# Three small loads at the end of the DMA queue instead of near its head, in a two-layer graph kernel

**Trace summary.** The page is one execution under the profiler, slowest core; times in us unless marked ns, Lnnn a source line. Parts: engine busy times, 40 slices in busy tenths (PEclk is TensorE's granted clock), DMA queues, the critical chain, the costliest instruction groups (busy, mean ns, idle before and its releaser), DMA issues.

```text
span 184.0 us, 2770 instructions; the slowest of 8 cores (181.7 to 184.0 us)
## 1 busy us (share of the span) xinstructions
PE 167.7 (91%) x888; PEld 142.3 (77%) x888; DVE 135.6 (74%) x362; ACT 82.2 (45%) x162; POOL 59.9 (33%) x61
## 2 busy tenths in 40 slices
PE   6963997996789499999999999999999999999993
PEld 6953786775669478887888888989888989988883
DVE  1819799999999999898992451664558768787643
ACT  2439485958706735655313115541134651325410
POOL 1219489995928975001930010110000002000000
PEclk9998799998799969999999999999999999999999
DMA  6598693000000000000000000000000001031014
GB/s 136 154 321 300 231 227 119 0 2 0 0 4 2 0 0 2 4 0 0 0 0 4 0 0 0 0 5 0 2 0 4 0 0 57 0 118 59 0 57 171
DMA packets 5614, 9.09 MB, mean 49 GB/s; under 512 B 864, under 2 KB 1632, under 8 KB 5600
## 3 DMA queue, kind: packets, MB, share of 16 engines
q1 hardware_dynamic: 5600, 8.92, 15.6%
HBM read 6.82 MB, written 2.10 MB: 48 GB/s over the span
## 4 chain that ended last, share of the span: by engine, by line
PE 68%; DVE 20%; DMA 5%; issue 4%; SPq 2%; DVEq 0%
PE bank L663 18%; PE bank L665 18%; PE bank L664 17%; DMA x_res<-x_dram 5%; PE bank L773 4%; PE bank L774 4%; DVE p_f L1070 4%; DVE p_lo L959 3%; DVE bn L991 2%; PE bank L786 2%; DVE x_res L1100 2%; PE bank L738 1%; DVE ha_lo L959 1%; DVE v_lo L959 1%; DVE v_row L1061 1%
## 5 line engine op out<-in xcount | busy, mean ns | idle before, releaser
L1111 DVE SCALAR_TENSOR_TENSOR z_lo<-z_hi,bank 128x512 fp32r<-128x512 f32 x16 | 10.6, 682 | 10.9 <-ACT z_hi L475 10.8
L991 DVE BATCH_NORM_STATS2 bn<-x_res 128x6 f32<-128x512 f32 x16 | 10.7, 685 | 7.8 <-DMA x_res<-x_dram 7.7
L475 ACT ACTIVATE z_hi<-bank 128x512 fp32r<-128x512 f32 x16 | 9.1, 598 | 16.0 <-PE bank L665 9.9
L277 POOL TENSOR_TENSOR rstd<-var,minus_half 128x2 f32<-128x2 f32 x7 | 5.1, 729 | 33.6 <-DVE var L1001 33.6
L1070 DVE TENSOR_SCALAR p_f<-v_row,col_b,col_a 128x512 f32<-128x512 f32 x16 | 15.8, 1026 | 0.1
L773 PE MATMUL bank<-z_hi 128*128 128x256 f32 x64 | 15.8, 286 | 0.0
L663 PE MATMUL bank<-wov_hi,ht_hi 128*128 128x512 f32 x32 | 13.5, 423 | 2.4 <-DVE ht_lo L959 2.4
L315 POOL TENSOR_TENSOR r_norm<-sq_lm,minus_half 128x2 f32<-128x2 f32 x4 | 2.7, 692 | 39.7 <-DVE sq_lm L1129 39.7
L774 PE MATMUL bank<-z_hi,z_lo 128*128 128x256 f32 x64 | 15.6, 282 | 0.0
L959 DVE TENSOR_TENSOR p_lo<-p_f,p_hi 128x512 fp32r<-128x512 f32 x12 | 14.2, 1202 | 0.2 <-issue 0.2
L663 PE MATMUL bank<-p_hi,ha_hi 128*128 128x512 f32 x32 | 13.2, 412 | 1.2 <-DVE p_lo L959 1.2
(11 more groups left out here) (146 smaller groups left out, 480.1 us busy)
## 6 DMA issues: line engine op xcount, KB each, us to landing
x_res<-x_dram SPq DMA_DIRECT2D x8, 256.0 KB, 5.0
out_dram<-x_res SPq DMA_DIRECT2D x7, 256.0 KB, 2.1
x_res<-w_o_t_dram SPq DMA_DIRECT2D x2, 512.0 KB, 7.0
k_both<-w_v_dram SPq DMA_DIRECT2D x2, 512.0 KB, 8.8
h<-w_lang_t_dram SPq DMA_DIRECT2D x2, 512.0 KB, 8.0
k_both<-w_grav_t_dram SPq DMA_DIRECT2D x2, 512.0 KB, 6.1
y<-adj_ext_dram SPq DMA_DIRECT2D x1, 258.0 KB, 4.9
adjz<-adj_dram SPq DMA_DIRECT2D x1, 256.0 KB, 8.6
```

The source lines that it names most:

```text
L277: pool.tensor_tensor(rstd[:, layer, n], var[:, layer, n], minus_half[:], ALU.pow).then_inc(s_rstd[layer], 1)
L475: act.activation(z_hi[:, e], z_bank[kind, i, e][:], ACT.Copy, scale=0.5).then_inc(s_zhi[kind], 1)
L991: dve.bn_stats(bn[:, layer, n, t], x_res[:, n, t]).then_inc(s_bn[layer], 1)
L1111: dve.scalar_tensor_tensor(out=z_lo[:, e], in0=z_hi[:, e].bitcast(fp32), scalar=-2.0, in1=z_bank[kind, i, e][:], op0=ALU.mult, op1=ALU.add ...
```

**Starting point.**

| | us |
|---|---|
| time, median of 3 runs (lowest, highest) | 185.54 (185.37, 185.84) |
| span of the profiled execution, slowest core (all cores) | 184.0 (181.7 to 184.0) |
| TensorE busy | 167.7 (91%) |
| VectorE busy | 135.6 (74%) |
| ScalarE busy | 82.2 (45%) |
| GpSimd busy | 59.9 (33%) |
| issue to landing, bias / gate / sigma | 4.6 / 6.6 / 7.0 |
| first use of the bias; start of the gate math on VectorE | 44.8; 94.3 |

**Reference program.**

```python
h = jnp.maximum(_layernorm(x), 0.0)                     # x is (32, 256, 512)
# layer 0
q = einsum('c,bcn->bn', wq, h); k = einsum('c,bcn->bn', wk, h)
scores = q[:, None, :] + k[:, :, None]
att = softmax(where(scores > 0, scores, 0.01 * scores))
agg = einsum('bcn,bmn->bcm', h, att)
x = x + relu(einsum('oc,bcm->bom', adj, agg) + bm[None, :, None])
# layer 1, h again from x
z_l, z_g, v = h @ W_lang.T, h @ W_grav.T, h @ W_V.T
A_l = relu(zn zn^T) * not_eye                           # zn: rows of z_l, normalised
A_g = exp(-d2(z_g) / (2 * sigma * sigma)) * not_eye     # sigma = exp(log_sigma)
K = w_l * rownorm(A_l * adj) + (1 - w_l) * rownorm(A_g * adj)   # w_l = sigmoid(gate_logit)
x = x + (K @ v) @ W_O.T
```

**Modification.** The load of the bias and the two loads of scalars are issued after the last load of weights, ahead of the first store, where they were fourth and behind the first half of W_O. The two exponentials stand in ScalarE's order behind `columns(2)`, where they were between the copies of W_V and W_O.

```diff
@@ SyncE's order
             load_x(0, 0)
             load_x(0, 1)
             load_ae()
-            load_bm()
             load_weight(O, 0)
-            load_scalars()
             load_weight(V, 0)
             load_x(1, 0)
             load_weight(V, 1)
...
             load_x(3, 0)
             load_x(2, 1)
             load_weight(GRAV, 1)
+            load_bm()
+            load_scalars()
             store(0, 0)
             store(0, 1)
             store(1, 0)
@@ ScalarE's order
             ha_high(0, 0)
             ha_high(0, 1)
             weight_high(V, 3)
-            gate_exps()
             weight_high(O, 2)
             weight_high(O, 3)
             ha_high(0, 2)
@@
             ha_high(2, 2)
             ha_high(2, 3)
             columns(2)
+            gate_exps()
             h2_make(0)
             rz_rows(1)
             ha_high(3, 0)
```

**Outcome.** Change in run time: -0.61%.

The changed kernel took 184.74 us (median of 9 runs, 183.98 to 185.21) beside 185.84 us for the kernel before (9 runs, 185.29 to 187.01): a ratio of 0.9939, 95% interval 0.9911 to 0.9967. It is faster, by 0.3 to 0.6%. Some runs fall into a slower state, and the ratios with their intervals leave those out where the medians count them, so that a ratio can differ a little from the quotient of two medians.

A forecast was written before the change was run, and what follows sets the result against it. The prediction took in-order VectorE, held by graph 1's load until 13.26 us, as the bound: -1.5 us at the load, +0.2 for exponentials, +0.1 for arrival differences gave -1.2 us, thus 184.3 us, range 182.7 to 185.9.

The forecast's parts named there:

- where the start is held: Before 24 us: in-order VectorE waits for graph 1's load until 13.26 us; VectorE and TensorE follow that load nearly without gap.
- what the three loads cost: Head of SyncE: removing three issues, 0.51 + 0.99 us, saves 1.50 us; their small packets leave the queues too, unpriced.
- the load of graph 1 and that of W_V land 1.5 us earlier: Near 12 to 13 us: graph 1's block lands about 1.5 us earlier, and ScalarE's first W_V copy moves as much.
- the cap: TensorE's adjacency product ends only at 12.14 us, so the takes can't start much before; gain capped near 1.5 us.
- the way to the other side: Transfers, not issues, set the landing: 0.3 us gained, 1.0 us lost at half clock, 186.2 us; chance of slower 0.14.
- the bias and the exponentials: Bias issued near 24.5 us, needed at 44.8, nobody waits; exponentials move to near 55 us, giving back at most 0.2 us.
- the gain is handed on: VectorE busy for all of 30 to 45 us, TensorE 80 to 110: the early gain passes on, +0.1 us for arrival differences.
- The clock: TensorE's granted clock was 0.58 for 3.8 us after its idle stretch; any change there was counted as nothing.

**Why the prediction was right in its time and wrong in its reason.**

**The cause.** The kernel is faster because the small packets of the two broadcast scalar loads left the head of the DMA queue. In the kernel before, 384 elements of 4 or 8 bytes (bias and scalars) stood among the first bulk loads, and between 8 and 10 us the DMA engines were busy for 0.36 of the time and moved 96 GB/s (mean of the cores), with W_V and graph 1 issued and waiting. After the change the same two microseconds show 0.98 and 318 GB/s, and ScalarE's first copy of W_V starts at 11.29 us instead of 12.26 (mean of the cores). On the slowest core of the kernel before the two scalars landed at 9.8 and 10.7 us, at the end of that stretch. With the bias load back near the head and only the scalars' loads at the end the ratio was 0.9940 (0.9919 to 0.9961), as much as the whole change's 0.9939 (0.9911 to 0.9967), and the mean core span was 1.02 us shorter, where the whole change's was 1.01. The changed kernel measured again gave 0.9970 (0.9944 to 0.9996), so the gain is 0.3 to 0.6%, 0.6 to 1.1 us.

**Right: where the start is held.** The forecast said that VectorE and TensorE are held near 13 us by loads and that nothing else there needs to change. The statistics of graph 1, the first thing VectorE held for, began 1.15 us earlier on the slowest core, 12.11 for 13.26, and TensorE's first product of W_O and W_V 0.84 us earlier, 15.81 for 16.65.

**Wrong: what the three loads cost.** The forecast took 1.50 us off for three issues on SyncE, each of which was to bring the loads behind it forward by its own length, and let the small packets leave the queues as a side matter without a price. With three one-element loads put back at the same places in the changed kernel W_V was issued at 3.94 us, 1.25 us later than in the changed kernel, and the time was 185.22 us beside its 185.34, the first copy of W_V at 11.30 us. The mean core span was 0.11 us longer (182.07 for 181.96), at equal granted clock 0.1 to 0.3 us. So the issues cost 0.3 us at most, and not 1.5. The packets did: one extra load with 384 separate elements, 0.69 us of issue, made the ratio to the kernel before 1.0189 (1.0137 to 1.0241), with the first copy of W_V at 15.17 us. The two sizes, 1.5 us for issues and 1.0 us for the hole in the transfers, lay near enough to each other that the time came out near the forecast: -1.2 us forecast, -1.1 us in the first measurement and -0.6 us in the second. That is luck and not an account of the cause.

The Trainium skill, page "DMA: Bandwidth & Descriptors", section "Specifications", wants at least 512 B in a transfer for line rate. The trace agrees in kind: from 8 to 10 us the eight cores moved 24 GB/s on average with the bias and scalars loaded twice near the head (5 on the slowest core), 96 with them loaded once there, and 318 with them at the end. The same page of the Trainium skill, section "Queues, rings and completion order", says that on each DMA engine the descriptors of a queue are consumed in ring order. That the bulk loads issued behind the small ones stop while those are on their way agrees with it.

**Wrong in size: the load of graph 1 and that of W_V land 1.5 us earlier.** Graph 1's statistics moved by 1.07 us on the mean of the cores (13.04 to 11.97) and W_V's first copy by 0.97 us (12.26 to 11.29). The forecast put the whole gain on the block of graph 1. In the kernel before, W_V through ScalarE's copies held VectorE almost as late: the first high half of W_O, which ScalarE copies behind W_V, was ready near 13.9 us (an estimate: two copies took 1.13 us from 13.36 us on), and VectorE took it up at 14.00. So the block of graph 1 alone, landing earlier, could have given about 0.1 us. After the change it is W_V that holds VectorE: the first low half of W_O waits 0.30 us for ScalarE. What the forecast named as the cap, the adjacency product's end at 12.14 us, wasn't what held: in the changed kernel that product ends at 12.04 us and VectorE takes its result only at 12.72, behind the statistics.

**Half right: the way to the other side.** The forecast's rival was that transfers and not issues set the landing, and it gave 0.3 us of gain at the load and 1.0 us of loss by the clock for that. Transfers do set it; but the moved loads were themselves the slow part of the transfers, the landing came 1.0 us earlier, and the clock didn't fall.

**Right: the bias and the exponentials.** The bias was issued at 23.4 us and took 6.7 us, its first reader came at 44.0 us. The exponentials ran at 54.98 us, long before VectorE's gate math at 93.4 us, and ScalarE's wait for GpSimd behind them shrank from 0.69 to 0.50 us. With the exponentials moved and the loads left, nothing was gained (ratio 1.003, 0.9999 to 1.0061), and at equal clock nothing changed: 183.42 us against 183.33 for cores at 0.972, 182.67 against 182.68 at 0.981. The 0.2 us that the forecast gave back for them doesn't show.

**Right: the gain is handed on.** In the changed kernel's second measurement the first copy of W_V came 0.80 us earlier than before (11.46 for 12.26) and the mean core span was 1.01 us shorter, and with the small loads issued twice a landing 3.05 us later made it 1.5% (2.8 us) slower, ratio 1.0151 (1.0120 to 1.0183). The chains of waits show the gain on its way. The 0.84 us of the first product are 0.83 us at a subtraction near 35 us (before, then after):

```profile
35.20 0.52 DVE p_lo L959
34.37 0.52 DVE p_lo L959
```

In the kernel before VectorE is busy for all of 30 to 45 us and TensorE for all of 80 to 110 us:

```profile
30.00:45.00 15.00, 13.05 (x68) 10.35 (x68) 15.00 (x43) 11.29 (x25) 12.82 (x12) 0.98 0.00 2
80.00:110.00 30.00, 30.00 (x140) 24.38 (x140) 21.33 (x48) 9.73 (x18) 7.28 (x7) 1.00 0.00 1
```

So little or nothing between 20 us and the end had slack to take up the change.

**The clock.** The forecast counted nothing for it, and it is a small part. Cores of equal mean granted clock are 0.6 to 0.9 us faster in the changed kernel, of 1.0 us in all. From 12 to 25 us the granted clock had a mean over the cores of 0.85 before and 0.91 after, and of 0.70 with the small loads doubled, where TensorE had no weight product until 18.2 to 21.0 us (15.9 to 17.3 before). A longer idle stretch there went with more time at 1.2 GHz, so part of the 2.8 us is clock: cores of equal mean clock were 1.9 to 2.1 us slower there, of 2.6 us in the mean span. For the gain it can't be the main thing: with the bias load back near the head the clock of that stretch was 0.84, no higher than before, and the ratio was 0.9940. With only the exponentials moved it was 0.81, which tells how far it varies from profile to profile.

**Open.** How the cost grows with the packets isn't settled. Against the changed kernel's two profiles (11.29 and 11.46 us) the first copy of W_V was 0.1 to 0.3 us later with the bias's 128 elements, 0.8 to 1.3 us with those and the scalars' 256, 3.9 to 4.0 us with 768 in six loads, and 3.7 to 3.9 us with 384 in one load of one source cell. So the number of packets alone doesn't give the size: with 384 packets the delay was 1 us or nearly 4. Whether it is the many reads of a single cell, which all eight cores make, or the many elements standing in one load, no run parts.

**What to carry to other kernels.**

In this kernel two loads that broadcast one number to 128 partitions each were small in bytes and long in the queue. What such a load costs is read from the DMA share and the GB/s of the stretch behind it, not from its issue. Where a stretch shows a hole in the DMA share while bulk loads are issued and waiting, look for small elements ahead of them in the queue, and put such loads behind the last load that somebody waits for. An issue that suddenly takes 2 to 6 us instead of 0.5 can be the same thing seen from SyncE; bulk loads alone held one for up to 1.9 us here.

**What the runs showed of the hardware that I had not expected.**

- Three issues of 0.34 to 0.45 us put ahead of the bulk loads cost nothing to be seen at the first copy of W_V (11.30 us beside 11.29 and 11.46). The DMA engines had earlier loads to move at that time (share 1.04 from 3 to 5 us on the slowest core), which may be why.
- A load of 1.5 KB in 384 elements, all read from one cell, delayed the first copy of W_V by 3.9 us (15.17 us for 11.29). The packets' own busy time doesn't show it: the DMA share falls (0.33 on the slowest core before, 0.06 with the loads doubled) while they are in the way.
- A load's issue on SyncE is held longer with many small elements ahead of it. The longest issue between 4 and 9 us took, over the eight cores, 1.2 to 2.4 us before, 2.0 to 3.4 us with the small loads doubled and 2.4 to 6.0 us with the 384 elements in one load. In the changed kernel it took 1.0 to 1.7 us, and with the one-element loads 0.8 to 1.9 us: bulk loads hold an issue too.
